# An expert stage with stationary weights, a table of turns and gathers two turns ahead

### Which function is being tuned?

```python
comb = _combine_weights(xf, Wg, bg, Wge, bge)   # 4 groups x 8 experts, the best 2 of 2 groups: 4 experts a node
h = jax.nn.gelu(jnp.einsum('nd,edm->nem', xf, W1) + b1, approximate=False)   # D=768, M=384
y = jnp.einsum('nem,emd->ned', h, W2) + b2
out = jnp.einsum('ne,ned->nd', comb, y)
x = x + out
```

### Which lines change?

The routing phase computes, beside the tiles per expert, a table that names the expert of every turn (etab), the offset of the turn in the expert's list (offs) and the number of turns. Each engine but TensorE and SyncE then runs one plain loop over the turns. The index numbers and gates of a turn are kept in a ring of four slots; find is done two turns ahead, and GpSimd issues the gather of turn i + 2 ahead of the scatter of turn i. There is still one buffer X. In the first product the weights are stationary and xT moves, so that h comes out transposed; its bias and gelu are one ScalarE operation in three pieces, and the transposes of h, their copy and VectorE's bias addition are gone. The biases are loaded once, and W1, W2 lie in memory in the order of the partitions. Empty turns at the start and end of the pipeline are gone.

```diff
+AHEAD = 3
+NTAB = MAXT + AHEAD + 1
...
+            pool.tensor_copy(codes[:, :, :, 0], ip[:]).then_inc(consts, 1)
+            pool.tensor_copy(codes[:, :, :, 1], it[:]).then_inc(consts, 1)
...
+            dve.wait_ge(tab_pe, 1)
+            step(dve.tensor_scalar(tiles_i[:], TB[0:NE, 0:1], float(SLOT - 1), None, ALU.add))
+            step(dve.tensor_scalar(tiles_i[:], tiles_i[:], SLOT.bit_length() - 1, None, ALU.logical_shift_right))
+            step(dve.tensor_copy(tiles[:], tiles_i[:]))
+            step(dve.tensor_scalar(tiles[:], tiles[:], 1.0, None, ALU.max))
+            dve.tensor_copy(tiles_w[:], tiles[:].to_broadcast([NE, P])).then_inc(tiles_ready, 1)
...
+            dve.wait_ge(tab_pe, 2)
+            step(dve.tensor_copy(ends[:], TB[0:NE, 8:9]))
+            dve.tensor_scalar(past[:], turn[0:NE, 0, :], ends[:], None, ALU.is_ge).then_inc(ends_ready, 1)
+            dve.tensor_copy(tstart[:], TB[0:1, 16:16 + NE])
+            dve.tensor_copy(ntile[:], TB[0:1, 72:72 + NE])
+            dve.tensor_copy(total[:], TB[0:1, 64:65]).then_inc(turns_ready, 1)
...
+            dve.wait_ge(tab_pe, 3)
+            dve.tensor_copy(etab[:], TB[0:1, 128:128 + NTAB])
+            dve.scalar_tensor_tensor(offs[:], TB[0:P, 256:256 + NTAB], -float(SLOT), turn[:, 1, :], ALU.mult, ALU.add)
...
+            pe.wait_ge(tiles_ready, 1)
+            pe.matmul(TB[0:NE, 8:9], tri[:, 0, :], tiles[:], start=True, stop=True)
+            pe.matmul(TB[0:1, 16:16 + NE], tiles[:], tri[:, 1, :], start=True, stop=True)
+            pe.matmul(TB[0:1, 72:72 + NE], tiles[:], ident[0:NE, 0:NE], start=True, stop=True)
+            pe.matmul(TB[0:1, 64:65], tiles[:], ones[0:NE, 0:1], start=True, stop=True).then_inc(tab_pe, 1)
+            pe.wait_ge(ends_ready, 1)
+            pe.wait_ge(turns_ready, 1)
+            pe.matmul(TB[0:1, 128:128 + NTAB], ones[0:NE - 1, 0:1], past[0:NE - 1, :], start=True, stop=True)
+            pe.matmul(TB[0:P, 256:256 + NTAB], tiles_w[0:NE - 1, :], past[0:NE - 1, :], start=True, stop=True
+                      ).then_inc(tab_pe, 1)
...
+def load_expert(eng, W1, W2, weights, w_loaded, e, b):
+    w1, w2 = weights
+    eng.dma_start(w1[:, b, :, :], W1[e, :, :, :].rearrange("o p k n -> p (o k) n")).then_inc(w_loaded[b], 16)
+    eng.dma_start(w2[:, b, :, :], W2[e, :, :, :].rearrange("o p k n -> p (o k) n")).then_inc(w_loaded[b], 16)
...
+        def expert_of(eng, n):
+            at = n if isinstance(n, int) else eng.snap(n)
+            return eng.value_load(etab[0:1, bass.ds(at, 1)], min_val=0, max_val=NE - 1)
+        def turns(eng):
+            return eng.value_load(total[0:1, 0:1], min_val=NE, max_val=MAXT)
+        def slot_of(eng, n):
+            return bass.ds(n % SLOTS if isinstance(n, int) else eng.snap(n & (SLOTS - 1), min_val=0,
+                                                                          max_val=SLOTS - 1), 1)
         @block.sync
         def _(sp):
             with sp.Fori(1, NE // NB) as i:
                 for b in range(NB):
...
+                    done = sp.value_load(tstart[0:1, bass.ds(i * NB + (b + 1 - NB), 1)], min_val=1, max_val=MAXT)
+                    sp.wait_ge(gemm2, done)
+                    load_expert(sp, W1, W2, weights, w_loaded, bass.ds(i * NB + b, 1), b)
         @block.gpsimd
         def _(pool):
             kw = dict(allow_small_or_imprecise_dtypes=True)
             pool.iota(iot[:], [[1, SLOT]], base=0, channel_multiplier=0, **kw).then_inc(consts, 1)
             pool.iota(pad[:], [[0, 1]], base=N, channel_multiplier=1, **kw).then_inc(consts, 1)
...
+            def gather(n):
+                pool.wait_ge(idx_ready, n + 1)
+                if not (isinstance(n, int) and n == 0):
+                    pool.wait_ge(x_turned, n)
+                    pool.wait_ge(gathered, n * 16)
+                pool.sem_inc(passed, 1)
                 pool.indirect_dma_start(X[:], None, xn2_dram, bass.IndirectOffsetOnAxis(ap=idG[:, 0:1], axis=0)
                                         ).then_inc(gathered, 16)
             def scatter(n):
...
+                pool.wait_ge(y_d, n + 1)
+                pool.wait_ge(y_a, n + 2)
+                pool.wait_ge(idS_ready, n + 1)
+                pool.sem_inc(passed, 1)
                 pool.indirect_dma_start(out, bass.IndirectOffsetOnAxis(ap=idS[:, 0:1], axis=0), y[:], None,
                                         compute_op=ALU.add).then_inc(added, 16)
...
+            gather(0)
+            gather(1)
+            end = turns(pool)
+            with pool.Fori(0, end) as i:
+                gather(i + 2)
+                scatter(i)
+            pool.wait_ge(gathered, end * 16 + 32)
+            pool.wait_ge(added, end * 16)
         @block.vector
         def _(dve):
...
+            def find(n):
+                e = expert_of(dve, n)
+                at = n if isinstance(n, int) else dve.snap(n)
+                if not (isinstance(n, int) and n == 0):
+                    dve.wait_ge(ids_done, n)
+                dve.scalar_tensor_tensor(Q[:], posm[:, :, bass.ds(e, 1)].to_broadcast([P, NT, SLOT]),
+                                         offs[:, bass.ds(at, 1)],
+                                         iot[:].unsqueeze(1).to_broadcast([P, NT, SLOT]),
+                                         ALU.subtract, ALU.is_equal).then_inc(q_ready, 1)
+            def indices(n):
+                slot = slot_of(dve, n)
+                dve.wait_ge(ids_done, n + 1)
+                if not isinstance(n, int):
+                    dve.wait_ge(y_a, n - 1)
+                dve.tensor_copy(cod[:], PI[:]).then_inc(ids_copied, 1)
+                dve.wait_ge(ids_copied, n + 1)
+                dve.scalar_tensor_tensor(gate[:, slot], cod[:, 5:6], cod[:, 4:5], cod[:, 3:4], ALU.add, ALU.add)
+                dve.scalar_tensor_tensor(idf[:, 0:1], cod[:, 1:2], float(P), cod[:, 0:1], ALU.mult, ALU.add)
+                dve.scalar_tensor_tensor(idf[:, 1:2], cod[:, 2:3], -1.0, pad[:], ALU.add, ALU.mult
+                                         ).then_inc(found, 1)
+                dve.wait_ge(found, n + 1)
+                dve.tensor_tensor(ids[:, slot], idf[:, 0:1], idf[:, 1:2], ALU.subtract).then_inc(ids_ready, 1)
+                dve.wait_ge(ids_ready, n + 1)
+                if not (isinstance(n, int) and n == 0):
+                    dve.wait_ge(gathered, n * 16)
+                dve.tensor_scalar(idG[:], ids[:, slot], 1.0, None, ALU.mult).then_inc(idx_ready, 1)
             def turn_x(n):
-                dve.wait_ge(x_half, n)
-                dve.wait_ge(gemm1, n)
+                dve.wait_ge(x_half, n + 1)
                 dve.tensor_copy(xT[:, 0:3, :], TX[0][:]).then_inc(xT_d, 1)
...
+            def second(n):
+                slot = slot_of(dve, n)
                 dve.wait_ge(added, n * 16)
...
+                dve.tensor_scalar(idS[:], ids[:, slot], 1.0, None, ALU.mult).then_inc(idS_ready, 1)
+                dve.wait_ge(gemm2, n + 1)
+                dve.tensor_scalar(y[:, 0:384], PY[0][:], gate[:, slot], None, ALU.mult).then_inc(y_d, 1)
+            dve.wait_ge(consts, 2)
+            find(0)
+            end = turns(dve)
+            indices(0)
+            find(1)
+            indices(1)
+            find(2)
+            turn_x(0)
+            with dve.Fori(0, end) as i:
+                indices(i + 2)
+                find(i + 3)
+                turn_x(i + 1)
+                second(i)
         @block.scalar
         def _(act):
             def turn_x(n):
-                act.wait_ge(x_turned, n)
-                act.wait_ge(gemm1, n)
+                act.wait_ge(x_turned, n + 1)
                 act.activation(xT[:, 3:6, :], TX[1][:], ACT.Copy).then_inc(xT_a, 1)
+            def first(n):
+                e = expert_of(act, n)
+                act.wait_ge(gemm2, n)
+                for m in range(KM):
+                    act.wait_ge(gemm1, n * KM + (m + 1))
+                    act.activation(hT[:, m, :], PH[m][:], ACT.Gelu, bias=b1T[:, bass.ds(act.snap(e * KM + m), 1)]
+                                   ).then_inc(h_gelu, 1)
             def second(n):
...
+                slot = slot_of(act, n)
+                act.wait_ge(idx_ready, n + 1)
+                act.wait_ge(added, n * 16)
+                act.wait_ge(gemm2, n + 1)
+                act.activation(y[:, 384:768], PY[1][:], ACT.Copy, scale=gate[:, slot]).then_inc(y_a, 1)
+            act.wait_ge(consts, 2)
+            act.activation(warm[:], pad[:], ACT.Gelu)
+            act.sem_inc(h_gelu, KM)
+            act.sem_inc(y_a, 1)
+            act.wait_ge(b1_loaded, 16)
+            end = turns(act)
+            turn_x(0)
+            with act.Fori(0, end) as i:
+                first(i)
+                turn_x(i + 1)
+                second(i)
         @block.tensor
         def _(pe):
...
+            def find(n):
+                e = expert_of(pe, n)
+                pe.wait_ge(q_ready, n + 1)
+                if not (isinstance(n, int) and n == 0):
```

(216 more changed lines are left out.)

92 lines of the change are left out of this document (18 added, 74 removed).

### Where does the old version spend its time?

The page is one execution under the profiler, slowest core; times in us unless marked ns, Lnnn a source line. Parts: engine busy times, 40 slices in busy tenths (PEclk is TensorE's granted clock), DMA queues, the critical chain, the costliest instruction groups (busy, mean ns, idle before and its releaser), DMA issues. The chain is left out here.

```text
span 2503.2 us, 33104 instructions
## 1 busy us (share of the span) xinstructions
PE 2151.3 (86%) x8696; PEld 1416.4 (57%) x8697; DVE 1173.4 (47%) x2660; ACT 443.4 (18%) x721; POOL 189.9 (8%) x205
## 2 busy tenths in 40 slices
PE   4998999796999952999999899579848888889997
PEld 2666666552555532788888455345724555555554
DVE  4113212333666647888887011366354444344442
ACT  1223121200111122222222000000001222222221
POOL 0000000000000001000000000000002222222221
PEclk9998998897999975999999899789758999999999
DMA  6001200313000047333332412721255777788653
GB/s 213 0 0 67 86 0 15 97 43 125 24 24 21 23 168 241 110 120 119 94 96 68 183 49 68 163 73 39 71 201 136 211 217 216 223 267 239 170 120 62
DMA packets 107207, 279.24 MB, mean 112 GB/s; under 512 B 10646, under 2 KB 55770, under 8 KB 105735
## 3 DMA queue, kind: packets, MB, share of 16 engines
q1 hardware_dynamic: 85399, 211.18, 26.4%
q0 software_dynamic: 15184, 55.37, 9.5%
q10 hardware_dynamic: 6560, 11.86, 1.3%
HBM read 214.80 MB, written 63.57 MB: 111 GB/s over the span
## 5 line engine op out<-in xcount | busy, mean ns | idle before, releaser
L1185 PE MATMUL gat_Z<-h,gat_wt 125*125 125x256 f32 (+1 forms) x1600 | 355.6, 381 | 20.6 <-DVE gat_wt L1101 20.6
L1185 PEld LDWEIGHTS gat_Z<-h,gat_wt 125*125 125x125 f32 x1600 | 298.6, 189 | 66.2 <-DVE gat_wt L1101 21.1
L2042 PE MATMUL ex_PH<-ex_w,ex_xT 128*128 x636 | 240.8, 533 | 23.6 <-DVE ex_xT L1891 15.5
L550 PE MATMUL mix_G<-mix_w,mix_xs 128*125 128x384 f32 x720 | 243.7, 489 | 0.0
L833 PE MATMUL count_G<-gnn_w,xnT 128*125 (+1 forms) x480 | 215.6, 599 | 18.0 <-issue 18.0
L2031 PE MATMUL ex_PY<-ex_w,ex_hT 128*128 (+1 forms) x660 | 223.8, 489 | 8.0 <-POOL ex_hT L1846 6.9
L1335 PE MATMUL gat2p_Y<-gat2p_w,gat2p_hT 128*125 128x384 f32 x640 | 208.3, 489 | 12.2 <-DMA gat2p_w<-in_L_gnn_W 12.2
L2042 PEld LDWEIGHTS ex_PH<-ex_w,ex_xT 128*128 128x128 f32 x636 | 127.5, 208 | 109.0 <-issue 47.2
L550 PEld LDWEIGHTS mix_G<-mix_w,mix_xs 128*125 128x125 f32 x720 | 133.5, 189 | 85.5 <-issue 3.3
L2031 PEld LDWEIGHTS ex_PY<-ex_w,ex_hT 128*128 128x128 f32 x660 | 126.2, 191 | 97.1 <-issue 10.9
L1335 PEld LDWEIGHTS gat2p_Y<-gat2p_w,gat2p_hT 128*125 128x125 f32 x640 | 120.9, 189 | 99.2 <-issue 13.9
(11 more groups left out here) (292 smaller groups left out, 2457.3 us busy)
## 6 DMA issues: line engine op xcount, KB each, us to landing
ex_w<-in_L_ffn_W SPq DMA_DIRECT2D x64, 1152.0 KB, 8.0
gat_cnt<-c_dram SPq DMA_DIRECT2D x50, 546.9 KB
h1T_dram<-gat_oT ACTq DMA_DIRECT2D x40, 250.0 KB, 2.0
gat2p_hT<-h1T_dram SPq DMA_DIRECT2D x10, 1000.0 KB, 4.8
mix_w<-in_L_mix_qkv_w SPq DMA_DIRECT2D x6, 1152.0 KB, 12.4
ct_dram<-count_out SPq DMA_DIRECT2D x40, 157.0 KB, 2.1
mix_w_slice<-in_L_gnn_W SPq DMA_DIRECT2D x6, 1024.0 KB, 10.8
gat2p_w<-in_L_gnn_W SPq DMA_DIRECT2D x4, 1536.0 KB, 13.6
```

Source lines behind the costliest of these rows:

```text
L550: last = pe.matmul(G[c][:], xs[b][:, k, :], w[:, k, c, :], start=(k == 0), stop=(k == KD - 1))
L1185: last = pe.matmul(Z[b][j][:], wt[b][:, s, :], h[:, s, bass.ds(hd, 1), j * HC:(j + 1) * HC + j], start=(s == 0), stop=(s == NT - 1))
L2042: last = pe.matmul(PH[:], xT[:, k, :], w1[:, bass.ds(b, 1), k, :], start=(k == 0), stop=(k == KD - 1))
```

### How long did it take before?

| What | Value |
|---|---|
| median of the runs | 2502.28 us |
| profiled execution: its own time / its span | 2504.93 us / 2503.2 us |
| mean granted clock of TensorE, whole span | 0.911 |
| TensorE busy | 2151.3 us, 86% |
| VectorE / ScalarE / GpSimd busy | 1173.4 / 443.4 / 189.9 us |
| 1950 to 2000 us: TensorE busy, granted clock, DMA share | 43.79 us, 0.93, 0.71 |
| 2300 to 2350 us: the same | 46.61 us, 1.00, 0.64 |
| turning h (L2021), 162 transposes | 28.6 us busy |
| TensorE waits at turn_x (L2014) for the gather, 1906 to 2484 us | 36.4 us in 21 turns |
| share of the chain of waits: DMA ex_X / PE ex_PH / PE ex_PY | 6% / 6% / 4% of the span |
| last second product (L2031) inside the loops, by the chain | 2478.80 us, 3.88 us long |
| last scatter issued / end of the span | 2491.36 us / 2503.2 us |

### What was predicted before the run?

The prediction took TensorE's loop, and in about 20 turns the gather behind the scatter, to bound the expert stage. Start near 1904 us, 52 turns of 9.7 (504) and about 14 gave 2422; it expected 2424 us, between 2398 and 2460.

### Did it help?

Run time went down by 4.5%.

| | before | after |
|---|---|---|
| median, us | 2502.48 (4 runs, 2500.26 to 2508.81) | 2390.94 (4 runs, 2379.01 to 2401.08) |
| ratio | | 0.9549, interval 0.9489 to 0.9608 |
| profiled execution, span | 2503.2 | 2380.1 |

The kernel is 111 us faster, 33 us beyond the predicted 2424 us and under the low end of the range, 2398 us. The runs of the new kernel fall in two groups, 2379 and 2382 against 2400 and 2401 us; the profiled one is of the faster group.

What follows compares the result with a forecast made beforehand.

Steps and rivals of the forecast that it cites:

- that ring: Expert stage, ring of the gather: with 0.87 us of turning, predicted near 9 us, just under TensorE's own loop.
- The gather starts as soon as X has been turned, ahead of the scatter: Expert stage: gather no longer issued behind the scatter, so most of the 1.4 us of waiting goes.
- The first product starts near 1904 us: Start of the expert stage: 1904 us against 1902 before, since its gather now waits for real indices.
- predicted sum of 2422 us: Whole kernel: start near 1904 us, 504 us for 52 turns, about 14 us at the end; 80 us less.
- A turn takes 9.7 us: Expert stage: 9.3 us on TensorE plus about 0.4 us, against about 11 us before; 52 turns are 504 us.
- TensorE's loop, predicted 9.3 us: Expert stage: TensorE's own work per turn, 9.62 us before, 9.3 us after the change.
- Short pieces hide their weight loads: First product: 36 pieces of 128 columns take 4.0 to 4.3 us, no change, judged by mix_R's 0.112 us each.
- The rival in which a piece costs its load's 0.19 us: First product takes 6.8 us, a turn 12.0, the kernel 2540 us; strongest way to slower, slower given 0.05.
- The allowance of 0.4 us for slow-clock stretches and late gathers: Expert stage: about 0.4 us a turn added to TensorE's 9.3 us, giving 9.7 us.
- TensorE's shorter loop: Expert stage: the turning of h leaves TensorE, about 0.4 us a turn.
- foreseen as a delay: Before the first product: its gather waits for real indices, moving the start from 1902 to near 1904 us.
- predicted 14: End of the kernel: last scatter, its landing and the scaling of y add about 14 us, 12 before.

Runs made afterwards that it cites:

- six later kernels: Kernel after the change with, in turn: find late; find late, one turn further ahead; three more transposes; old loads; b1 load alone; no later loads. Ratios 0.9536 to 0.9968.

### Why was the prediction wrong?

**The main cause of the outcome.** The gather of the next X is issued 0.93 us after X has been turned and no longer 3.17 us after it (medians), so TensorE, which had waited 36.4 us in 21 turns at the end of that ring, now waits 5.4 us in 7. A turn went from 11.01 to 9.47 us, which is 89 of the 123 us between the two profiled executions. Two things stood in the gap, side by side: the row numbers, which were found only after the turning, and the issue of a scatter. The change takes out both, and the first was tested. With the finding moved back behind the turning alone, the new kernel takes 2486.59 us against 2491.6 of the old one (ratio 0.9968 instead of 0.9549); with the finding at the same place but for one more turn ahead the ratio is 0.9614. So without the lookahead 0.035 to 0.042 of the time is lost again, 88 to 105 of the 111 us, though that undoing also lengthened find and the gather's issue and so may overstate it. It is not the lookahead's share alone, as the next paragraph shows.

**"The gather starts as soon as X has been turned, ahead of the scatter": right, but half of the reason.** In the old kernel the scatter did stand before the gather: its issue ended last in 18 of the 21 turns in which TensorE waited. In the new one TensorE turns X before its second product and not after it, so the gather no longer stands behind the scatter of the product just finished; it still follows a late scatter of the turn before in 20 of 47 cases, at 1.90 us at most. But the numbers had come only 0.35 us before the scatter's end in 14 of those 18 turns (1.1 to 1.4 us in the other 4), and the prediction did not name them. With the gather ahead of the scatter and the numbers late, nearly nothing is won (2486.59 against 2491.6 us). The opposite kernel, with early numbers and the gather behind the scatter, was not run; by the old rows the gap would have stayed near 3 us in those 18 turns, an estimate from the scatter's end, which comes 0.65 us before the gather (median). So each half is worth little without the other; that this holds for the scatter's half is read from the rows and not shown by a run.

**"The first product starts near 1904 us": this step failed, by 29 us,** most of the 42 between the predicted sum of 2422 us and the profiled span of 2380.1. It started at 1874.75. Three things moved it, two of which the change doesn't touch: earlier stages ended 6.6 us sooner, and the routing products ran at full clock in 18.3 us and not at half in 34.1. That is a matter of the run, and so luck: of the six later kernels, which leave the products as they are, two ran them at half clock and four at full. The third belongs to the change: the first weight loads are issued faster. With the old order of the weights in memory and the bias repeated on 128 partitions put back, the routing phase began 15 us later and the kernel took 2409.68 us, 0.9672 of before. The time from the first routing product to the routing phase's first large copy parts loads and clock: with old loads it is 47.5 us at half clock (the old kernel) and 37.9 at full, with new loads 35.4 to 35.5 at half and 22.5 at full. So the loads are worth 12 to 15 us and the clock 10 to 13 us of the 29. The prediction had looked at the loads only as traffic during the turns.

**"A turn takes 9.7 us": it took 9.47,** 12 us over 52 turns. Its parts:
- TensorE's loop, predicted 9.3 us, is 9.05. The old loop of 9.62 us held 0.33 us for turning h and also 0.41 us in which the first product waited for the copy of the turned X, which the second product now covers; the second product itself takes 4.04 and not 3.87 us. Short pieces hide their weight loads, as read from an earlier product with short pieces (320 in 35.7 us): 4.12 us for the first product, inside 4.0 to 4.3. The rival in which a piece costs its load's 0.19 us, 2540 us in all, did not come.
- The allowance of 0.4 us for slow-clock stretches and late gathers has the right size, by luck: the turn is 0.42 us above the loop, but for another reason. There is no slow clock between 1900 and 2358 us. The old stage averaged 0.95, which is up to 29 us of TensorE's time (an estimate: 0.05 of 575 us). The half clock came with TensorE's waits: at 0.95 where the wait was put back, at 1.00 where it was taken away again.
- What costs most of it is the scatter, which the prediction passed over. y has one buffer, and in the chain single scatters take up to 11 us while weights are being loaded. Without the later weight loads the scatter is gone from the chain and a turn takes 9.15 us.

**TensorE's shorter loop was worth little.** Three more transposes in every turn of the new kernel, as many as the turning of h took, lengthened the stage by 3.4 us.

**Start-up and tail.** Index numbers must now exist before the first gather: 4.1 us more, foreseen as a delay. The end takes 13.4 us from the last second product, predicted 14.

**The range.** The median of 2391 us lies 7 us below it, and two of the new kernel's four executions, 2400 and 2401 us, lie inside. Half clock or full in the routing products, which the change leaves alone, moves the start of the routing phase by 13 us with the new loads, more than this distance. That this decided it is not shown: the two executions inside the range have no trace.

### What carries over to other kernels?

Follow a ring of transfers all the way round: buffer freed, addresses computed, transfer issued, transfer landed, buffer used. Whatever in it doesn't depend on the buffer, here the finding of row numbers, belongs one step further ahead. Look at the instruction that ends the issuing engine's wait, and also at the one that ended just before it: of two waits that end 0.35 us apart, taking out one wins 0.35 us. When that ring is opened, name the next one (here the output buffer and its scatter) before summing up. And count loads at the end of a block by the time that their issuing takes, since the next block waits for it.

### What did the runs show of the hardware?

- A gather of 128 rows is issued by GpSimd in 0.99 us, but in 2.12 us (2121 ns is the mean of 39 between 1906 and 2350 us) where VectorE builds Q at the same time. The kernel with find at its old place, then the one with find a turn further ahead, where Q comes after the gather, from the timelines:

```profile
2030.90 1.55 DVE L1894 SCALAR_TENSOR_TENSOR ex_Q<-posm,offs,ex_iota 125x1280 bf16<-125x1280 f32 x1 [0.70 <-issue]
2031.19 2.12 POOL L1867 DMA_INDIRECT ex_X<-xn_dram,ex_idG  x1 [6.16 <-DVE ex_idG L1915]
```

```profile
2050.81 0.99 POOL L1867 DMA_INDIRECT ex_X<-xn_dram,ex_idG  x1 [1.61 <-DVE ex_idG L1918]
```

  The Trainium skill, GPSIMD Engine Reference, section Specifications, says that GpSimd shares its SBUF interfaces with VectorE and contends with its instructions of two SBUF inputs. Q is one, and the trace agrees, with 1.1 us a gather. The delay follows the overlap: in the kernel after the change the 25 gathers clear of Q take 0.99 us, and 20 that share 0.8 to 0.9 us with it take 1.7 us; those of 2.12 us share 1.25 us.
- TensorE fell to half clock although it was busy for 90% of the old stage (514.98 of 575 us), with 21 waits for a gather of 2.7 us at most. The Trainium skill, TensorE: Matmul & The Clock Gate, section on HAM oscillation, describes matmul kernels that swing between the two clocks because they wait for transfers. This trace agrees in kind: 0.95 with the waits, 1.00 without.
- 36 matmul pieces of 128 columns, each with its own 128x128 weights in 32 bits, take the same time as 12 of 384 columns: 4.12 and 4.13 us.
